# DLRM tower on 8 cores: inputs that arrive together laid side by side, 9 loads in place of 21

## The chip, the cores and the metric

The kernel runs on 8 cores of one Trainium2 chip, the same program on each, with 128 of the 1,024 samples per core. The time is device microseconds of the slowest core. The span is the time from the first to the last instruction of a core.

## The reference, cut to what matters

```python
e = stack([tbl_f[ids[:, f]] for f in range(39)], axis=1)      # 1024 x 39 x 16
z0 = einsum('bid,bjd->bdij', e, e)                            # layer 0: all pairs of fields
cur0 = relu(z0 @ W0)                                          # 39*39 -> 128
next_h, direct0 = split(cur0, 2)                              # 64 and 64
z1 = einsum('bid,bjd->bdij', e, next_h)
cur1 = relu(z1 @ W1)                                          # 39*64 -> 128
h = concatenate([sum_d(direct0), sum_d(cur1), dense_ctx])     # 208
h = relu(h @ W_top1 + b_top1); h = relu(h @ W_top2 + b_top2)
y = h @ W_top3
```

Embedding rows of 39 tables are fetched by id, go through two layers of a compressed interaction network (products of pairs of fields, weighted sums), and the sums over the embedding width go through a small MLP.

## The kernel before, in words

Columns are (sample, embedding element). A core's 128 samples are worked in five stages: two halves of the first quarter (256 columns each), then three quarters of 512 columns. For every stage there are groups of up to four tiles: TensorE replicates rows of the fields by matmuls with 0/1 selection matrices (`replicate`, L437, L460, L476, L491), VectorE multiplies them with the copies of the fields or with the hidden rows (`product`, L367), and TensorE adds the products, weighted, into PSUM (`weigh`, L534). The order of the 35 groups is written out by hand in `GROUPS`; layer 0 of a stage comes ahead of its layer 1, and stages overlap.

Loads: SyncE issues all plain loads on one queue, in program order (L225 to L244): identifiers and offsets (20 KB each), the selection matrices for the first two stages (512 KB), the two pieces of layer 0's weights (410 KB each, 117 partitions), a second selection matrix (192 KB), then layer 1's weights in five pieces of 256 KB. Ahead of the second of the five pieces SyncE waits for the first five gathers (L235). Ahead of the selection matrices for later stages (L239) it waits for the next five gathers; the inputs of the MLP follow (L244).

VectorE adds identifiers and offsets to row numbers (L399), which release GpSimd's 40 gathers (L253, one row of 64 bytes for each of 128 partitions). Layer 0's weights are symmetric pairs: VectorE waits for both pieces and adds them (L402). Only then, in program order, it takes up the gathered rows of the first stage, splits them into three bf16 parts and transposes them (`split`, L342 to L350), which releases TensorE's copy and replication (L437). Before that TensorE runs eight warm-up matmuls on the selection matrices once they are in (L557 to L560). ScalarE rounds layer 1's weights (`w1_high_piece`, L282) at group 5, VectorE takes the remainders. TensorE waits for piece `part` of layer 1's weights at the groups of the first stage (L521). The MLP at the end (L567 to L589) waits for all eight of its inputs.

Of the kernel before, what the change touches and what calls it, by code (L numbers as in the profile page):

```python
# [10 lines left out]
F32 = mybir.dt.float32  # L11
# [129 lines left out]
TOP_LOADS = 8  # L141
# [3 lines left out]
def program(nc, dense_t, ids, offsets, table, w0_a, w0_b, w1, sel_half, sel1_half, sel0, sel1,  # L145
            wt1, bt1, wt2, bt2, wt3, y):
    with ExitStack() as ctx:
        def sb(name, shape, dt):
            return ctx.enter_context(nc.sbuf_tensor(name, shape, dt))
# [4 lines left out]
        def sem(name):  # L154
            return ctx.enter_context(nc.semaphore(name))

        w0_sb, w0_t = sb("w0_sb", [K0, C0, L], F32), sb("w0_t", [K0, C0, L], F32)
        w1_sb = sb("w1_sb", [P, PAIRS, LANES, L], F32)
        w1_high, w1_low = sb("w1_high", [P, PAIRS, LANES, L], F32R), sb("w1_low", [P, PAIRS, LANES, L], F32R)
        wt1_cur, wt1_dir = sb("wt1_cur", [L, H1], F32), sb("wt1_dir", [HID + DENSE, H1], F32)  # L160
        wt2_sb, wt3_sb = sb("wt2_sb", [P, H1 // P, H2], F32), sb("wt3_sb", [P, H2 // P], F32)
        bt1_sb, bt2_sb = sb("bt1_sb", [P, H1 // P], F32), sb("bt2_sb", [P, H2 // P], F32)
# [4 lines left out]
        sel0_sb, sel1_sb = sb("sel0_sb", [P, C0 + 1, P], BF16), sb("sel1_sb", [P, PAIRS, P], BF16)  # L167

        ids_sb, offsets_sb = (sb(name, [P, QUARTERS, PER_LANE], I32) for name in ("ids_sb", "offsets_sb"))
# [27 lines left out]
        w1_in = [sem(f"w1_in_{p}") for p in range(PAIRS)]  # L197
# [27 lines left out]
        @block.sync  # L225
        def _(sp):
            for dst, src in ((ids_sb[:, :, :], ids), (offsets_sb[:, :, :], offsets)):
                sp.dma_start(dst, src).then_inc(ids_in, 16)
            sp.dma_start(sel_half_sb[:, :, :, :], sel_half).then_inc(sel_half_in, 16)
            for dst, src in ((w0_sb[:, :, :], w0_a), (w0_t[:, :, :], w0_b)):  # L230
                sp.dma_start(dst, src).then_inc(w0_in, 16)
            sp.dma_start(sel1_half_sb[:, :, :], sel1_half).then_inc(sel1_half_in, 16)
            for p in range(PAIRS):
                if p == 1:
                    sp.wait_ge(rows_in[0], 16 * HALF_TURNS)  # L235
                sp.dma_start(w1_sb[:, p, :, :], w1[:, p, :, :]).then_inc(w1_in[p], 16)
# [38 lines left out]
        def _(act):  # L275
# [52 lines left out]
        def _(dve):  # L328
# [104 lines left out]
        def _(pe):  # L433
# [7 lines left out]
            def copy(b):  # L441
# [10 lines left out]
                pe.wait_ge(sel_in, 32)  # L452
# [57 lines left out]
            def weigh(g):  # L510
# [9 lines left out]
                if layer and b == 0:  # L520
                    pe.wait_ge(w1_in[part], 16)  # L521
# [150 lines left out]
```

## Time and profile before

| | us |
|---|---|
| median of 3 runs | 153.75 |
| lowest, highest | 153.29, 154.19 |
| the profiled execution's own time | 153.93 |
| its span (slowest core, core 1) | 152.1 |
| spans of the eight cores | 148.1 to 152.1 |
| TensorE busy, core 1 | 127.4 (84%) |
| VectorE busy, core 1 | 92.3 (61%) |
| GpSimd busy, core 1 | 68.1 (45%) |

Rows of a timeline give the start, the duration, the engine and line, the work (output<-input), how many instructions were merged, and in brackets the idle time of the engine ahead of it with what ended it. "SPq" is SyncE's queue: these rows are the issues of transfers, not the transfers. The program's names appear without numbers (w_sb is w0_sb or w1_sb, w_t is w0_t). PEclk is the granted TensorE clock, 1.00 being full speed; the DMA share is the mean busy share of the core's 16 DMA engines.

### The profile page before, as it was taken

Reading aid. Unit: us, or ns where it says so; the run is one execution under the profiler, and the core shown is the slowest. Engines: PE = TensorE matmul, PEld = TensorE weight load, DVE = VectorE, ACT = ScalarE, POOL = GpSimd, SP = SyncE. Lnnn points to the kernel's source line nnn. Section 1 sums busy time; section 2 is a strip of 40 time slices with the busy share of each in tenths; the row PEclk is TensorE's granted clock in tenths of the full one; section 3 lists DMA queues with packets and bytes.
Section 4 is the critical chain, followed back from the end, with each engine's and each line's share of the span. In section 5 each row is a group of like instructions: output and inputs, shape, how many; then the busy total and the mean of one; then the engine's idle time right before and its main releaser. Section 6 shows DMA issues by size and latency. Waiting matters only on the chain.

```text
span 152.1 us, 1337 instructions; the slowest of 8 cores (148.1 to 152.1 us)
## 1 busy us (share of the span) xinstructions
PE 127.4 (84%) x503; PEld 69.5 (46%) x503; DVE 92.3 (61%) x108; ACT 32.9 (22%) x54; POOL 68.1 (45%) x57
## 2 busy tenths in 40 slices
PE   0080689499999779974999999698999999999984
PEld 0020357386676443541444345244543554556572
DVE  0007351347997875399755589976766697966140
ACT  3000100901101100320300264223022823323031
POOL 0677440244544257352534766066006825767000
PEclk9999556779999999999699999999999999999999
DMA  4882837300000001000000000000000000000000
GB/s 27 222 238 50 250 116 126 128 4 9 4 4 2 2 6 8 9 2 2 4 4 4 4 0 0 0 0 4 0 0 0 0 0 0 0 0 4 0 2 0
DMA packets 3996, 4.71 MB, mean 31 GB/s; under 512 B 1611, under 2 KB 2524, under 8 KB 3990
## 3 DMA queue, kind: packets, MB, share of 16 engines
q1 hardware_dynamic: 2710, 4.30, 10.7%
q0 software_dynamic: 1280, 0.33, 3.0%
q8 instruction: 4, 0.07, 0.2%
q14 instruction: 2, 0.02, 0.0%
HBM read 4.63 MB, written 0.00 MB: 30 GB/s over the span
## 4 chain that ended last, share of the span: by engine, by line
PE 39%; DVE 10%; issue 2%; ACT 2%; DVEq 0%
PE acc L534 23%; DVE z L367 6%; PE acc L552 3%; PE acc L550 3%; PE acc L551 3%; PE rep L491 2%; PE rep L476 2%; PE acc L582 1%; DVE parts L346 1%; PE rep L576 1%; DVE top_cur L421 1%; DVE top_dir L386 1%; ACT z_high L287 1%; PE acc L547 1%; DVE z_high L381 0%
## 5 line engine op out<-in xcount | busy, mean ns | idle before, releaser
L534 PE MATMUL acc<-z,w_sb 128*128 128x256 f32 (+4 forms) x214 | 84.7, 524 | 0.0
L367 DVE TENSOR_TENSOR z<-rep,hidden 128x1024 f32<-128x1024 f32 x40 | 47.4, 1216 | 22.4 <-PE rep L491 10.4
L253 POOL DMA_INDIRECT gathered<-table,rows_at x40 | 40.2, 1004 | 45.6 <-DVE z L367 33.7
L534 PEld LDWEIGHTS acc<-z,w_sb 128*128 128x128 f32 (+2 forms) x214 | 40.5, 202 | 20.7 <-issue 13.4
L270 POOL TENSOR_TENSOR z_low<-z,z_high 128x1024 fp32r<-128x1024 f32 (+1 forms) x13 | 27.8, 2135 | 26.6 <-ACT z_high L287 26.5
L287 ACT ACTIVATE z_high<-z 128x1024 fp32r<-128x1024 f32 (+1 forms) x18 | 15.3, 865 | 53.4 <-DVE z L367 53.4
L367 DVE TENSOR_TENSOR z<-rep,x_copies 117x1024 f32<-117x1024 f32 (+2 forms) x16 | 16.9, 1087 | 14.6 <-PE rep L437 5.5
L550 PE MATMUL acc<-z_high,w_high 128*128 128x512 f32 x25 | 16.2, 649 | 0.0
L559 PE MATMUL rep<-sel_half_sb 128*128 128x512 bf16 x8 | 3.6, 631 | 8.2 <-DMA sel_half_sb<-sel_half 8.2
L552 PE MATMUL acc<-z_low,w_high 128*128 128x512 f32 x25 | 9.8, 394 | 0.0
L551 PE MATMUL acc<-z_high,w_low 128*128 128x512 f32 x25 | 9.8, 392 | 0.0
L476 PE MATMUL rep<-x_parts,sel_sb 128*128 128x512 bf16 x21 | 5.6, 383 | 4.3 <-DVE z L367 4.3
L437 PE MATMUL rep<-x_half,sel_half_sb 128*128 128x256 bf16 x28 | 6.1, 386 | 3.3 <-DVE z L367 3.3
L296 ACT ACTIVATE hidden<-acc 64x512 f32<-64x512 f32 (+1 forms) x5 | 2.5, 499 | 28.3 <-PE acc L534 28.3
L491 PE MATMUL rep<-x_parts,sel_sb 32*128 32x512 bf16 x60 | 5.9, 384 | 2.3 <-DVE z L367 2.3
L491 PEld LDWEIGHTS rep<-x_parts,sel_sb 32*128 32x128 bf16 x60 | 1.5, 90 | 13.0 <-DVE z L367 9.6
L550 PEld LDWEIGHTS acc<-z_high,w_high 128*128 128x128 f32 x25 | 4.9, 195 | 4.3 <-issue 3.9
L551 PEld LDWEIGHTS acc<-z_high,w_low 128*128 128x128 f32 x25 | 4.7, 189 | 4.3 <-issue 3.9
L278 ACT ACTIVATE x_copies<-acc 117x512 f32<-117x512 f32 (+1 forms) x5 | 2.6, 510 | 18.5 <-issue 14.2
L437 PEld LDWEIGHTS rep<-x_half,sel_half_sb 128*128 128x128 bf16 x28 | 3.5, 132 | 5.3 <-DVE z L367 4.0
L476 PEld LDWEIGHTS rep<-x_parts,sel_sb 128*128 128x128 bf16 x21 | 1.7, 97 | 8.9 <-DVE z L367 6.1
L402 DVE TENSOR_TENSOR w_sb<-w_sb,w_t 117x896 f32<-117x896 f32 x1 | 1.1, 1092 | 7.5 <-issue 7.5
(49 smaller groups left out, 68.4 us busy)
## 6 DMA issues: line engine op xcount, KB each, us to landing
w_sb<-w SPq DMA_DIRECT2D x5, 256.0 KB
gathered<-table,rows_at POOLq DMA_INDIRECT x40
sel_half_sb<-sel_half SPq DMA_DIRECT2D x1, 512.0 KB, 6.5
wt_sb<-wt SPq DMA_DIRECT2D x1, 512.0 KB
w_sb<-w_a SPq DMA_DIRECT2D x1, 409.5 KB
w_t<-w_b SPq DMA_DIRECT2D x1, 409.5 KB
sel_sb<-sel SPq DMA_DIRECT2D x1, 256.0 KB
wt_cur<-wt SPq DMA_DIRECT2D x1, 256.0 KB
```

The costliest lines, as they stand in the source:

```text
L253: pool.indirect_dma_start(out=gathered[:, q, turn, :], out_offset=None, in_=table, in_offset=bass.IndirectOffsetOnAxis(ap=rows_at[:, q, tu ...
L270: pool.tensor_tensor(z_low[:, g % NZ, a:e, :], z[:, g % NZ, a:e, :], z_high[:, g % NZ, a:e, :].bitcast(F32), ALU.subtract)\
L287: nc.scalar.activation(z_high[:, g % NZ, a:e, :], z[:, g % NZ, a:e, :], ACT.Copy)\
L367: nc.vector.tensor_tensor(z[0:rows, g % NZ, a:e, 0:width], rep[0:rows, a:e, 0:width], over_tiles(other, e - a), ALU.mult).then_inc(prod_do ...
L437: last = nc.tensor.matmul(out, sel_half_sb[:, place, sel, 0:rows], half_of(x_half[:, half, :], place), start=(place == 0), stop=(place == ...
L476: last = nc.tensor.matmul(rep[:, j, :], sel0_sb[:, c, :], x_parts[:, b - HALVES, :], start=True, stop=True)
L491: last = nc.tensor.matmul(rep[:, j, :], sel1_sb[rows, part, :], x_parts[rows, b - HALVES, :], start=True, stop=True)
L534: last = nc.tensor.matmul(out, w, z[0:k, slot, j, 0:width], start=(part == 0 and j == whole[0]), stop=(final and not split and j == whole[ ...
L550: nc.tensor.matmul(out, w1_high[:, part, j, :], z_high[:, slot, j, :], start=False, stop=False)
L551: nc.tensor.matmul(out, w1_low[:, part, j, :], z_high[:, slot, j, :], start=False, stop=False)
L552: last = nc.tensor.matmul(out, w1_high[:, part, j, :], z_low[:, slot, j, :], start=False, stop=end)
L559: nc.tensor.matmul(rep[:, GROUP - 1, :], sel_half_sb[:, 0, 0, :], sel_half_sb[:, 0, 0:QCOLS // P, :].rearrange("k c m -> k (c m)"), start= ...
```

## The change

On the host, inputs that are loaded together are laid side by side in one array, and the kernel loads each such array with one transfer into one SBUF tensor; the old names become slices of it. Identifiers and offsets become `rows` (320 bytes per partition), the two pieces of layer 0's weights `w0` (7,168 bytes per partition), the two later selection matrices `sel` (416 KB), and seven of the MLP's eight inputs `top` (1.03 MB, with 48 rows of zeros to fill the partitions of one block). Layer 1's weights come in two transfers: piece 0 as before, pieces 1 to 4 in one of 1 MB, behind the same wait. Counts of semaphores follow. No compute instruction is added or removed.

```diff
-TOP_LOADS = 8
+TOP_LOADS = 2
+TOP_COLS = 2 * H1 + H1 // P * H2 + H2 // P + H1 // P + H2 // P
+TOP_SMALL = tuple((TOP_COLS - a, TOP_COLS - e) for a, e in ((8, 6), (6, 2), (2, 0)))
...
-        w0_sb, w0_t = sb("w0_sb", [K0, C0, L], F32), sb("w0_t", [K0, C0, L], F32)
+        w0_both = sb("w0_both", [K0, 2, C0, L], F32)
+        w0_sb, w0_t = w0_both[:, 0], w0_both[:, 1]
...
+        top_sb = sb("top_sb", [P, TOP_COLS], F32)
+        wt1_cur, wt1_dir = top_sb[:, 0:H1], top_sb[0:HID + DENSE, H1:2 * H1]
+        wt2_sb = top_sb[:, 2 * H1:2 * H1 + H1 // P * H2].rearrange("p (c n) -> p c n", n=H2)
+        wt3_sb, bt1_sb, bt2_sb = (top_sb[:, a:e] for a, e in TOP_SMALL)
...
+        sel_sb = sb("sel_sb", [P, C0 + 1 + PAIRS, P], BF16)
+        sel0_sb, sel1_sb = sel_sb[:, 0:C0 + 1], sel_sb[:, C0 + 1:]
+
+        rows_sb = sb("rows_sb", [P, 2, QUARTERS, PER_LANE], I32)
+        ids_sb, offsets_sb = rows_sb[:, 0], rows_sb[:, 1]
...
-        w1_in = [sem(f"w1_in_{p}") for p in range(PAIRS)]
+        w1_in = [sem(f"w1_in_{p}") for p in range(2)]
...
-            for dst, src in ((ids_sb[:, :, :], ids), (offsets_sb[:, :, :], offsets)):
-                sp.dma_start(dst, src).then_inc(ids_in, 16)
+            sp.dma_start(rows_sb[:, :, :, :], rows).then_inc(ids_in, 16)
             sp.dma_start(sel_half_sb[:, :, :, :], sel_half).then_inc(sel_half_in, 16)
-            for dst, src in ((w0_sb[:, :, :], w0_a), (w0_t[:, :, :], w0_b)):
-                sp.dma_start(dst, src).then_inc(w0_in, 16)
+            sp.dma_start(w0_both[:, :, :, :], w0).then_inc(w0_in, 16)
             sp.dma_start(sel1_half_sb[:, :, :], sel1_half).then_inc(sel1_half_in, 16)
-            for p in range(PAIRS):
-                if p == 1:
-                    sp.wait_ge(rows_in[0], 16 * HALF_TURNS)
-                sp.dma_start(w1_sb[:, p, :, :], w1[:, p, :, :]).then_inc(w1_in[p], 16)
+            sp.dma_start(w1_sb[:, 0, :, :], w1[:, 0, :, :]).then_inc(w1_in[0], 16)
+            sp.wait_ge(rows_in[0], 16 * HALF_TURNS)
+            sp.dma_start(w1_sb[:, 1:, :, :], w1[:, 1:, :, :]).then_inc(w1_in[1], 16)
             sp.wait_ge(rows_in[1], 16 * HALF_TURNS)
-            for dst, src in ((sel0_sb[:, :, :], sel0), (sel1_sb[:, :, :], sel1)):
-                sp.dma_start(dst, src).then_inc(sel_in, 16)
-            for dst, src in ((top_dir[HID:, :], dense_t), (wt3_sb[:, :], wt3),
-                             (bt1_sb[:, :], bt1), (bt2_sb[:, :], bt2),
-                             (wt1_cur[:, :], wt1[HID:HID + L, :]), (wt1_dir[0:HID, :], wt1[0:HID, :]),
-                             (wt1_dir[HID:, :], wt1[HID + L:, :]), (wt2_sb[:, :, :], wt2)):
+            sp.dma_start(sel_sb[:, :, :], sel).then_inc(sel_in, 16)
+            for dst, src in ((top_dir[HID:, :], dense_t), (top_sb[:, :], top)):
                 sp.dma_start(dst, src).then_inc(top_in, 16)
...
-                act.wait_ge(w1_in[p], 16)
+                act.wait_ge(w1_in[min(p, 1)], 16)
...
-            dve.wait_ge(ids_in, 32)
+            dve.wait_ge(ids_in, 16)
...
-            dve.wait_ge(w0_in, 32)
+            dve.wait_ge(w0_in, 16)
...
-                pe.wait_ge(sel_in, 32)
+                pe.wait_ge(sel_in, 16)
...
-                    pe.wait_ge(w1_in[part], 16)
+                    pe.wait_ge(w1_in[min(part, 1)], 16)
```

## Rows read from the trace of the kernel before

**Rows 1.** the page, part 4: the chain that ended last, by engine
```profile
PE 39%; DVE 10%; issue 2%; ACT 2%; DVEq 0%
```

**Rows 2.** busy time by stretch, core 1: start:end, length, engines, PEclk, DMA share, GB/s
```profile
45.00:140.00 95.00, 88.19 (x322) 43.40 (x320) 69.49 (x75) 23.94 (x34) 46.77 (x33) 0.98 0.03 2
```

**Rows 3.** timeline of core 1, start: start us, us, engine, line, work, idle before
```profile
1.19 0.41 SPq L228 DMA_DIRECT2D offsets_sb<-offsets  x1
1.64 0.42 SPq L229 DMA_DIRECT2D sel_half_sb<-sel_half  x1
2.11 0.50 SPq L231 DMA_DIRECT2D w_sb<-w_a  x1
2.65 0.38 SPq L231 DMA_DIRECT2D w_t<-w_b  x1
...
4.17 0.20 DVE L399 CUSTOM_DVE_ANT_0 rows_at<-ids_sb,offsets_sb 128x80 uint16<-128x80 uint16 x1 [3.03 <-DMA offsets_sb<-offsets]
4.65 1.09 POOL L253 DMA_INDIRECT gathered<-table,rows_at  x1 [4.20 <-DVE rows_at L399]
...
8.16 3.59 PE L559 MATMUL rep<-sel_half_sb 128*128 128x512 bf16 x8 [8.16 <-DMA sel_half_sb<-sel_half]
...
11.86 1.09 DVE L402 TENSOR_TENSOR w_sb<-w_sb,w_t 117x896 f32<-117x896 f32 x1 [7.49 <-issue]
...
13.44 0.36 DVE L342 CAST parts<-gathered 128x80 bf16<-128x80 f32 x1 [0.49 <-DMA gathered<-table,rows_at]
...
15.52 0.68 PE L437 MATMUL acc<-x_half,sel_half_sb 128*117 128x256 bf16 x2 [3.76 <-DVE x_half L350]
```

**Rows 4.** timeline of core 3, the same start
```profile
2.84 0.20 DVE L399 CUSTOM_DVE_ANT_0 rows_at<-ids_sb,offsets_sb 128x80 uint16<-128x80 uint16 x1 [1.70 <-DMA offsets_sb<-offsets]
...
11.30 1.09 DVE L402 TENSOR_TENSOR w_sb<-w_sb,w_t 117x896 f32<-117x896 f32 x1 [8.26 <-DMA w_t<-w_b]
...
14.96 0.68 PE L437 MATMUL acc<-x_half,sel_half_sb 128*117 128x256 bf16 x2 [4.50 <-DVE x_half L350]
```

**Rows 5.** busy time by stretch, core 1, two stretches of the loads
```profile
3.00:4.00 1.00, 0.00 (x0) 0.00 (x0) 0.00 (x0) 0.00 (x0) 0.00 (x0) 1.00 1.15 68
...
6.00:8.00 2.00, 0.00 (x0) 0.00 (x0) 0.00 (x0) 0.00 (x0) 1.72 (x2) 1.00 1.00 268
```

**Rows 6.** timeline of core 2, first work on gathered rows
```profile
13.21 0.23 DVE L342 CAST parts<-gathered 128x80 bf16<-128x80 f32 x1 [1.35 <-DMA gathered<-table,rows_at]
```

**Rows 7.** timeline of core 1, where the other loads are issued and used
```profile
13.36 1.74 SPq L236 DMA_DIRECT2D w_sb<-w  x4
...
19.80 0.80 SPq L239 DMA_DIRECT2D sel_sb<-sel  x2
...
22.77 0.71 DVE L350 STREAM_TRANSPOSE x_half<-parts 128x512 bf16<-128x512 bf16 x1
...
26.37 0.38 PE L437 MATMUL acc<-x_half,sel_half_sb 128*117 128x256 bf16 x2
...
28.05 2.69 ACT L282 ACTIVATE w_high<-w_sb 128x512 fp32r<-128x512 f32 x5
...
50.38 0.38 PE L453 MATMUL acc<-x_parts,sel_sb 128*117 128x512 bf16 x1
...
144.66 1.16 PE L572 MATMUL rep<-top_dir,wt_dir 80*128 80x128 f32 x8
```

**Rows 8.** the page, part 2: granted TensorE clock in 40 slices
```profile
PEclk9999556779999999999699999999999999999999
```

**Rows 9.** spans and mean granted clock of two cores
```profile
core 1: 152.1 us, clock 0.944
core 2: 148.1 us, clock 0.965
```

**Rows 10.** timelines of core 4 (first row) and of core 1 (second row)
```profile
21.32 5.49 PE L534 MATMUL acc<-z,w_sb 117*128 117x256 f32 x12
...
37.53 1.99 PE L534 MATMUL acc<-z,w_sb 128*128 128x256 f32 x8
```

More of the change, by code:

```diff
@@ L139, with program @@
 HIGH_W1_AT = 5
-TOP_LOADS = 8
+TOP_LOADS = 2
+TOP_COLS = 2 * H1 + H1 // P * H2 + H2 // P + H1 // P + H2 // P
+TOP_SMALL = tuple((TOP_COLS - a, TOP_COLS - e) for a, e in ((8, 6), (6, 2), (2, 0)))
 WARM_UP = 8
-def program(nc, dense_t, ids, offsets, table, w0_a, w0_b, w1, sel_half, sel1_half, sel0, sel1,
-            wt1, bt1, wt2, bt2, wt3, y):
+def program(nc, dense_t, rows, table, w0, w1, sel_half, sel1_half, sel, top, y):
     with ExitStack() as ctx:
@@ L155, in sem @@
             return ctx.enter_context(nc.semaphore(name))
-        w0_sb, w0_t = sb("w0_sb", [K0, C0, L], F32), sb("w0_t", [K0, C0, L], F32)
+        w0_both = sb("w0_both", [K0, 2, C0, L], F32)
+        w0_sb, w0_t = w0_both[:, 0], w0_both[:, 1]
         w1_sb = sb("w1_sb", [P, PAIRS, LANES, L], F32)
         w1_high, w1_low = sb("w1_high", [P, PAIRS, LANES, L], F32R), sb("w1_low", [P, PAIRS, LANES, L], F32R)
-        wt1_cur, wt1_dir = sb("wt1_cur", [L, H1], F32), sb("wt1_dir", [HID + DENSE, H1], F32)
-        wt2_sb, wt3_sb = sb("wt2_sb", [P, H1 // P, H2], F32), sb("wt3_sb", [P, H2 // P], F32)
-        bt1_sb, bt2_sb = sb("bt1_sb", [P, H1 // P], F32), sb("bt2_sb", [P, H2 // P], F32)
+        top_sb = sb("top_sb", [P, TOP_COLS], F32)
+        wt1_cur, wt1_dir = top_sb[:, 0:H1], top_sb[0:HID + DENSE, H1:2 * H1]
+        wt2_sb = top_sb[:, 2 * H1:2 * H1 + H1 // P * H2].rearrange("p (c n) -> p c n", n=H2)
+        wt3_sb, bt1_sb, bt2_sb = (top_sb[:, a:e] for a, e in TOP_SMALL)
         sel_half_sb = sb("sel_half_sb", [P, HALVES, C0 + 1, P], BF16)
         sel1_half_sb = sb("sel1_half_sb", [P, PAIRS + 1, P], BF16)
-        sel0_sb, sel1_sb = sb("sel0_sb", [P, C0 + 1, P], BF16), sb("sel1_sb", [P, PAIRS, P], BF16)
-        ids_sb, offsets_sb = (sb(name, [P, QUARTERS, PER_LANE], I32) for name in ("ids_sb", "offsets_sb"))
+        sel_sb = sb("sel_sb", [P, C0 + 1 + PAIRS, P], BF16)
+        sel0_sb, sel1_sb = sel_sb[:, 0:C0 + 1], sel_sb[:, C0 + 1:]
+        rows_sb = sb("rows_sb", [P, 2, QUARTERS, PER_LANE], I32)
+        ids_sb, offsets_sb = rows_sb[:, 0], rows_sb[:, 1]
         rows_at = sb("rows_at", [P, QUARTERS, PER_LANE], I32)
@@ L651 @@
     w1 = np.concatenate([w1, w1[-1:]]).reshape(LANES, PAIRS, P, L).transpose(2, 1, 0, 3)
-    shared = {
-        "offsets": by_turn(by_slot), "table": np.concatenate(tables),
-        "w0_a": w0[pair_a], "w0_b": w0[pair_b], "w1": w1,
-        "sel_half": sel_half, "sel1_half": sel1_half, "sel0": sel0, "sel1": sel1,
-        "wt1": a["W_top1"], "bt1": a["b_top1"].reshape(H1 // P, P).T,
-        "wt2": a["W_top2"].reshape(H1 // P, P, H2).transpose(1, 0, 2), "bt2": a["b_top2"].reshape(H2 // P, P).T,
-        "wt3": a["W_top3"].reshape(H2 // P, P).T,
+    wt1 = a["W_top1"]
+    wt1_dir = np.concatenate([wt1[0:HID], wt1[HID + L:], np.zeros((P - HID - DENSE, H1), np.float32)])
+    top = np.concatenate([
+        wt1[HID:HID + L], wt1_dir, a["W_top2"].reshape(H1 // P, P, H2).transpose(1, 0, 2).reshape(P, -1),
+        a["W_top3"].reshape(H2 // P, P).T, a["b_top1"].reshape(H1 // P, P).T, a["b_top2"].reshape(H2 // P, P).T],
+        axis=1)
+    shared = {
+        "table": np.concatenate(tables), "w0": np.stack([w0[pair_a], w0[pair_b]], axis=1), "w1": w1,
+        "sel_half": sel_half, "sel1_half": sel1_half, "sel": np.concatenate([sel0, sel1], axis=1), "top": top,
     }
@@ L662 @@
     dense = a["dense_ctx"].reshape(CORES, SAMPLES, DENSE).transpose(0, 2, 1)
-    maps = [{**shared, "ids": by_turn(ids[c]), "dense_t": np.ascontiguousarray(dense[c])}
+    offsets = by_turn(by_slot)
+    maps = [{**shared, "rows": np.stack([by_turn(ids[c]), offsets], axis=1), "dense_t": np.ascontiguousarray(dense[c])}
             for c in range(CORES)]
```

## The prediction

> **What bounds the kernel now.** I read the page's chain first [rows 1]: of the chain that ended last TensorE holds the largest share, 39%, and no DMA stands in that line. The busy times by stretch say why [rows 2]: from 45 to 140 us TensorE is busy 88.19 of 95 us while the DMA engines are at 0.03 of their time. So a transfer can cost time only ahead of that stretch. The timeline of the start [rows 3] shows that the first matmul on real data (L437) starts at 15.52 us, and that nearly all ahead of it hangs on loads: SyncE issues them one after another on one queue, VectorE makes the row numbers (L399) at 4.17, GpSimd gathers from 4.65, VectorE adds the two pieces of layer 0's weights (L402) only at 11.86, takes up the gathered rows (L342) at 13.44, and its transpose releases the copy at 15.52. From there on each stage waits for the one before it, so a shift of 15.52 should reach the end nearly whole. The same start on core 3 [rows 4] and the first gathered rows on core 2 [rows 6] tell how the two sides of that wait stand.
>
> The profiled execution is 153.93 us for a span of 152.1, so 1.83 us lie around the span; it is 0.18 above the median of the runs, 153.75. I take 1.83 as unchanged and subtract the gain from the median.
>
> **The change, part by part.**
>
> *Identifiers and offsets in one transfer.* The offsets are issued at 1.19 and the large selection load at 1.64 [rows 3]. Without the second issue everything behind it on SyncE's queue moves up by 0.45 us. That is the first term, 0.45. The one transfer has the same 40 KB, in 128 rows of 320 bytes in place of 256 of 160. The row sum at L399 started at 4.17 on core 1, 2.98 us after the offsets' issue, and at 2.84 on core 3, 1.65 after it [rows 3, 4]. Going out 0.45 earlier and landing like core 3's, the rows would be known at about 2.4 to 2.8 on every core, and the first gather would be issued up to 1.7 us sooner than 4.65.
>
> Does a late offsets transfer also delay the loads behind it? From 3 to 4 us core 1's DMA engines are full (1.15) and move only 68 GB/s, against 268 from 6 to 8 us [rows 5]: the first reads of a tensor are slow. Core 3, whose offsets came early, starts L402 at 11.30 against 11.86. The bound above is that difference, 0.56; below, nothing, since the cores differ in other ways too. I take 0.3, nearer the middle, as core 1 is the slowest core and the one to be mended.
>
> *Layer 0's weights in one transfer.* The issues at 2.11 and 2.65 become one [rows 3]. The queue is already full at this time, so an earlier issue of the second half buys nothing by itself, and the bytes (819 KB) are the same. What may go is a second start on a new tensor. The trace doesn't show it apart; the bounds are nothing and, from the slow stretch, one us less 68/268 of it, 0.75 us. I take 0.2, since the second piece's start lies behind other packets and is partly covered, as core 1's first large load was not. L402 waits for both pieces now, so joining them delays nothing.
>
> *Sum at the start:* 0.45 + 0.3 + 0.2 = 0.95 us off L402. L342 has to follow. On core 1 it comes 0.49 us after L402's end (11.86 + 1.09 + 0.49 = 13.44), and on core 2 it waits 1.35 [rows 3, 6], so on some cores gathered rows arrive after the weights. These rows arrive with the end of the same bulk, and their issue is earlier by more than 0.95; I let them follow in full.
>
> **Against a rule.** The row says 0.45 us from issue to issue, with the landings overlapping. The Trainium skill (DMA: Bandwidth & Descriptors, Rules for kernel authors) says that a transfer under 64 KB is mostly overhead and that small ones should be joined, and its section on the anatomy of one DMA puts the fixed part at about 2.0 us; estimated by that page, the offsets' transfer paid in series would give 2.0 in place of the first two terms.
>
> *Layer 1's weights, four pieces in one.* Piece 0 stays. SyncE issues the four others from 13.36 in 1.74 us [rows 7], after a wait for the first five gathers that stays too. One issue of 1 MB takes their place. It moves the same bytes; the first piece is known only when all have landed. Users: ScalarE's copies (L282) from 28.05 and TensorE's second group of layer 1 behind them, some 13 us later than the last issue, so the coarser wait is free. Cost 0. Were this cover gone, the price would be at most the load's length, 1 MB at 268 GB/s, 3.9 us.
>
> *Gathers six to ten share the engines with that load.* Their landing ends SyncE's wait before L239, which is issued at 19.80. The transpose of these rows ends at 22.77 + 0.71 = 23.48 and the copy that reads it runs at 26.37 [rows 7], so they can come 2.89 us late at least. Cost 0.
>
> *Selections in one, the top's seven weights in one.* Two issues become one (416 KB) and seven one, 1.03 MB with 96 KB of zero padding. First use of the selections is the copy at 50.38, of the top's weights the matmuls at 144.66 [rows 7], 30 and 120 us after the issue. Nothing waits on SyncE behind them but the store of the result. Cost 0, gain 0. The semaphore counts change, the instructions that wait don't.
>
> Total: 153.75 - 0.95 = **152.8 us**, 0.6% less. Its own range: gain 0.45 (first term only) to 0.45 + 0.56 + 0.75 = 1.76, that is 152.0 to 153.3.
>
> **The rivals.**
>
> *A. The gathers don't follow.* L342 is set by the gathered rows on core 2. Core 3 had its row numbers 1.33 us before core 1 and yet started its first copy only 0.56 earlier (14.96 against 15.52), just what L402 explains [rows 3, 4]. If the gathers land when they do now, L402 moves and L342 doesn't: 153.75 us. For it speaks core 2's row; against it, that the gathers' descriptors wait behind a bulk that itself ends earlier. Also within this case: other cores' clocks decide which core is slowest. Chance 0.16.
>
> *B. Larger rows hold the gathers up; slower.* Place: the five gathers of the first stage, between L253 and L342, where there is no slack. Weight rows grow from 3,584 to 7,168 bytes. At 268 GB/s an engine moves 16.75 GB/s, so one row takes 0.21 us now and 0.43 then. If each gather has to stand behind one row in full, five gathers lose 5 x 0.21 = 1.07 and the change is even; behind two, 2.15, for 153.75 - 0.95 + 2.15 = 154.95 us. It decides from 0.19 us per gather (0.95 / 5) on. Against it: the first gather of core 1 is issued at 4.65 and the whole set is in by 13.36 anyway, near the bulk's end, so the gathers run behind the bulk today. Chance 0.05. The Trainium skill (DMA: Bandwidth & Descriptors, Queues, rings and completion order) says that an engine changes between queues only after a whole packet, which is this rival's mechanism; no row here shows the size of a packet.
>
> *C. Fixed times in series.* If a transfer's 1.65 us (offsets, core 3) stood in the path twice, for the offsets and for the second piece of layer 0's weights, the gain would be 3.3: 150.45 us. Against it speaks the issue rhythm of 0.45 with landings that overlap. Chance 0.03. This is what the Trainium skill's rule on small transfers, named above, comes to; with its 2.0 us twice it would be 149.75, an estimate by that page.
>
> *D. The clock stays up.* The granted clock falls to 0.5 (1.2 GHz, from 2.4) about 15 us into the span and stays there for some 10 [rows 8], after TensorE idled 3.76 us between the eight warm-up matmuls and the first copy [rows 3]. Core 3 idled 4.50. Both ends of this gap move up by about as much, so I expect it unchanged. Were it to stay shorter on every core, the twelve matmuls that took 5.49 us would take 12/8 of 1.99, 2.99 [rows 10]: 2.5 us less, 150.3 us. It must happen on all eight, since the slowest counts; core 2 has a higher mean clock than core 1 and a span of 148.1 against 152.1 us [rows 9], and that doesn't help the time. Chance 0.04.
>
> **How the numbers follow.** The forecast has 0.72, A 0.16, B 0.05, C 0.03, D 0.04. A measurement of this kernel can tell some 0.5% from no change, that is 152.98 to 154.52. The forecast's range falls below 152.98 where the gain is over 0.77; of its 0.72 I give that 0.45, and 0.27 to the rest. Faster: 0.45 + 0.03 + 0.04 = 0.52. Same: 0.27 + 0.16 = 0.43. Slower: 0.05. The range holds the forecast's own range and A's 153.75, and a little below for runs like the lowest of before: 151.8 to 153.8, which leaves out B, C and D, 0.12, and some edges.
>
> **What would show it.** In the changed profile: the selection load issued near 1.2; row numbers known by 2.8 on all cores, with little spread; L402 on the slowest core near 10.9, L342 near 12.5, the first copy near 14.6; spans of 147 to 151. A is shown by a wait ahead of L342 that has grown by as much as L402 moved; B by gathers landing later than now; C by L402 before 9; D by a PEclk row without a low stretch. The forecast is wrong if L402 moves less than 0.4 us, or if the first copy moves and the end doesn't.

## The result, and the profile after

The changed kernel takes 152.82 us in the median of 20 runs (151.86 to 153.84), against 153.76 us for the kernel before (153.29 to 154.19). The ratio is 0.9942, 95% interval 0.9923 to 0.996: 0.6% faster, a small change, but clear of 1. In some executions the cores of one die run at a lower granted clock than those of the other; ratios leave these out, medians hold all runs, and the mean spans below leave out only runs over 1.5% above the fastest of their kernel in that session. The profiled execution took 152.15 us for a span of 150.3 us on core 2, so 1.85 us lie around the span, as before (1.83). The two profiled spans differ by 1.8 us, the medians by 0.94; the mean over the eight cores, which depends less on one core, went from 150.18 to 148.90 in the two profiles.

The page after: its span, the granted clock in 40 slices, and the chain that ended last by engine.

```profile
span 150.3 us, 1325 instructions; the slowest of 8 cores (146.7 to 150.3 us)
...
PEclk9997555999999999999599999999999999999999
...
PE 39%; DVE 10%; issue 2%; ACT 2%; DVEq 0%
```

The chain has the same shares as in [rows 1], and the low stretch of the clock is still there, as in [rows 8]. What moved lies ahead of the first matmul on real data. The timeline of the slowest core, core 2, answers to [rows 3]:

```profile
1.18 0.42 SPq L235 DMA_DIRECT2D sel_half_sb<-sel_half  x1
1.65 0.44 SPq L236 DMA_DIRECT2D w_both<-w  x1
...
2.69 0.20 DVE L399 CUSTOM_DVE_ANT_0 rows_at<-rows_sb 128x80 uint16<-128x80 uint16 x1 [1.55 <-DMA rows_sb<-rows]
3.17 1.09 POOL L253 DMA_INDIRECT gathered<-table,rows_at  x1 [2.73 <-DVE rows_at L399]
...
6.83 3.33 PE L559 MATMUL rep<-sel_half_sb 128*128 128x512 bf16 x8 [6.83 <-DMA sel_half_sb<-sel_half]
...
10.71 1.09 DVE L402 TENSOR_TENSOR w_both<-w_both 117x896 f32<-117x896 f32 x1 [7.82 <-DMA w_both<-w]
...
12.20 0.33 SPq L240 DMA_DIRECT2D w_sb<-w  x1
12.28 0.37 DVE L342 CAST parts<-gathered 128x80 bf16<-128x80 f32 x1 [0.47 <-DMA gathered<-table,rows_at]
...
14.38 0.68 PE L437 MATMUL acc<-x_half,sel_half_sb 128*117 128x256 bf16 x2 [4.21 <-DVE x_half L350]
```

The selection load is issued at 1.18 for 1.64. Row numbers are known at 2.69 for 4.17, the warm-up starts at 6.83 for 8.16, the weight sum (L402) at 10.71 for 11.86, the first work on gathered rows (L342) at 12.28 for 13.44 and the first copy at 14.38 for 15.52. The slowest core is another one than before, so these differences are no measure of the change. This table has the means over the eight cores of each profile, from the timeline of every core:

| mean of 8 cores, us | row numbers (L399) | weight sum (L402) | L342 | first copy (L437) | from first copy to the end | span |
|---|---|---|---|---|---|---|
| before | 3.84 | 11.04 | 12.83 | 14.82 | 135.36 | 150.18 |
| after | 2.85 | 10.36 | 12.01 | 14.03 | 134.87 | 148.90 |

The first copy comes 0.79 us sooner in the mean. The other 0.5 us of the two profiles' mean spans lie behind it and need not be the change's: what follows the first copy takes 132.2 to 136.7 us on the eight cores after, and took 132.9 to 136.6 before, by where each core's low stretches of the clock fall.

Two stretches of the loads on core 2 after, with the columns of [rows 5]:

```profile
2.00:3.00 1.00, 0.00 (x0) 0.00 (x0) 0.20 (x1) 0.02 (x1) 0.00 (x0) 1.00 1.14 59
...
6.00:8.00 2.00, 1.17 (x3) 0.43 (x4) 0.00 (x0) 0.00 (x0) 1.70 (x2) 1.00 0.98 301
```

On this core the slow first reads are still there: engines full (1.14) at 59 GB/s, a microsecond earlier than before. They are not there on every core. From 2 to 4 us, core 2 and below it core 3:

```profile
2.00:4.00 2.00, 0.00 (x0) 0.00 (x0) 0.20 (x1) 0.02 (x1) 0.82 (x1) 1.00 0.90 46
...
2.00:4.00 2.00, 0.00 (x0) 0.00 (x0) 0.20 (x1) 0.02 (x1) 0.80 (x1) 1.00 1.02 175
```

Four of the eight cores (1, 3, 4 and 6) move 175 to 241 GB/s in these 2 us, the others 45 to 75; before, all eight moved 44 to 110. The experiments show what this is worth. Then the loads of the later stages, with their size and the time from issue to landing:

```profile
top_sb<-top SPq DMA_DIRECT2D x1, 1028.0 KB, 7.1
w_sb<-w SPq DMA_DIRECT2D x1, 1024.0 KB, 6.1
...
sel_sb<-sel SPq DMA_DIRECT2D x1, 416.0 KB, 5.3
```

and, from the timeline of core 2, where they are issued and used, in answer to [rows 7]:

```profile
18.85 0.33 SPq L242 DMA_DIRECT2D sel_sb<-sel  x1
...
19.69 0.42 SPq L244 DMA_DIRECT2D top_sb<-top  x1
...
21.63 0.71 DVE L350 STREAM_TRANSPOSE x_half<-parts 128x512 bf16<-128x512 bf16 x1
...
26.21 0.63 PE L437 MATMUL acc<-x_half,sel_half_sb 128*117 128x256 bf16 x2
...
27.93 2.18 ACT L282 ACTIVATE w_high<-w_sb 128x512 fp32r<-128x512 f32 x4
```

```profile
48.59 0.38 PE L453 MATMUL acc<-x_parts,sel_sb 128*117 128x512 bf16 x1
```

```profile
142.91 1.16 PE L572 MATMUL rep<-top_dir,top_sb 80*128 80x128 f32 x8
```

Layer 1's weights, issued at 12.20, landed 6.1 us later at 18.3; their first user (L282) is at 27.93. The selections, issued at 18.85 and landed after 5.3, are used at 48.59, the top's inputs at 142.91. The second set of gathered rows is transposed by 21.63 + 0.71 = 22.34 and read at 26.21, so its slack grew from 2.89 to 3.87 us. None of these is a wait.

### The profile page after: what moved, and what is told of

It reads as the page before. It is cut to its first block, busy times and chain, and to the rows that moved or that the text cites. A ratio compares the mean times of both kernels' runs of the same rounds, so it can differ in the third digit from the quotient of the medians.

```text
span 150.3 us, 1325 instructions; the slowest of 8 cores (146.7 to 150.3 us)
## 1 busy us (share of the span) xinstructions
PE 126.7 (84%) x503; PEld 69.3 (46%) x503; DVE 92.4 (61%) x108; ACT 32.9 (22%) x54; POOL 68.2 (45%) x57
## 2 busy tenths in 40 slices
DMA packets 2458, 4.81 MB, mean 32 GB/s; under 512 B 910, under 2 KB 1695, under 8 KB 2196
## 3 DMA queue, kind: packets, MB, share of 16 engines
q1 hardware_dynamic: 1172, 4.40, 10.0%
## 4 chain that ended last, share of the span: by engine, by line
PE 39%; DVE 10%; issue 2%; ACT 2%; DVEq 0%
PE acc L534 24%; DVE z L367 6%; PE acc L550 3%; PE acc L552 3%; PE acc L551 3%; PE rep L491 2%; PE rep L476 2%; PE acc L582 1%; DVE parts L346 1%; PE rep L576 1%; DVE top_cur L421 1%; DVE top_dir L386 1%; ACT z_high L287 1%; PE acc L547 1%; DVE z_high L381 0%
## 5 line engine op out<-in xcount | busy, mean ns | idle before, releaser
L534 PE MATMUL acc<-z,w_sb 128*128 128x256 f32 (+2 forms) x144 | 55.0, 501 | 0.0
L534 PEld LDWEIGHTS acc<-z,w_sb 128*128 128x128 f32 (+1 forms) x144 | 25.9, 192 | 11.8 <-issue 7.3
L534 PE MATMUL acc<-z,w_both 117*128 117x512 f32 (+1 forms) x70 | 30.1, 571 | 0.0
L534 PEld LDWEIGHTS acc<-z,w_both 117*128 117x128 f32 x70 | 14.4, 218 | 8.8 <-issue 6.4
L437 PE MATMUL rep<-x_half,sel_half_sb 128*128 128x256 bf16 x28 | 5.2, 346 | 3.1 <-DVE z L367 3.1
L402 DVE TENSOR_TENSOR w_both<-w_both 117x896 f32<-117x896 f32 x1 | 1.1, 1093 | 7.8 <-DMA w_both<-w 7.8
```

The source lines that it names most:

```text
L437: last = nc.tensor.matmul(out, sel_half_sb[:, place, sel, 0:rows], half_of(x_half[:, half, :], place), start=(place == 0), stop=(place == ...
L534: last = nc.tensor.matmul(out, w, z[0:k, slot, j, 0:width], start=(part == 0 and j == whole[0]), stop=(final and not split and j == whole[ ...
```

## The experiments

All were timed in 5 rounds against the kernel before, on the same chip as it. "Mean span" is the mean over runs of the mean span of the eight cores, with 1.96 standard errors over the runs.

| kernel | median us | ratio to before, 95% interval | L402 | L342 | first copy | mean span |
|---|---|---|---|---|---|---|
| rows_only | 152.82 | 0.9962 (0.9933 to 0.9991) | 10.61 | 12.20 | 14.20 | 149.21 +- 0.30 |
| w0_only | 153.43 | 0.9984 (0.9953 to 1.0015) | 10.89 | 12.86 | 14.84 | 149.86 +- 0.31 |
| late_only | 153.32 | 0.999 (0.9959 to 1.0021) | 10.79 | 12.68 | 14.65 | 149.86 +- 0.38 |
| spare_load | 153.3 | 0.996 (0.9925 to 0.9995) | 10.83 | 12.44 | 14.48 | 149.50 +- 0.42 |
| spare_again | 153.16 | 0.9964 (0.9939 to 0.9988) | 10.45 | 12.22 | 14.27 | 149.78 +- 0.37 |
| rows_undone | 153.39 | 0.999 (0.9956 to 1.0025) | 10.76 | 12.62 | 14.66 | 149.65 +- 0.33 |
| sum_after_split | 152.43 | 0.9927 (0.9901 to 0.9953) | (13.93) | 12.08 | 14.06 | 149.09 +- 0.28 |
| loads_behind | 151.96 | 0.9899 (0.985 to 0.9947) | 9.72 | 10.93 | 12.97 | 148.31 +- 0.25 |
| split_and_behind | 151.99 | 0.9895 (0.985 to 0.9939) | (12.97) | 11.14 | 13.11 | 148.32 +- 0.38 |
| weights_behind | 152.93 | 0.9952 (0.9927 to 0.9976) | (17.30) | 10.77 | 12.81 | 148.81 +- 0.23 |
| warm_20 | 153.27 | 0.9963 (0.992 to 1.0006) | 10.21 | 11.95 | 14.05 | 147.61 +- 0.49 |

L402, L342 and first copy are means over the eight cores of one profile; in brackets the weight sum stands behind the split. The kernel before ran along: 153.46 us in the median beside rows_only, w0_only, late_only and spare_load, with a mean span of 150.01 +- 0.16; 153.64 beside rows_undone, sum_after_split, loads_behind and split_and_behind, 149.90 +- 0.29; 153.84 beside the others, 150.10 +- 0.18. The changed kernel's mean span is 149.02 +- 0.17 over its 20 runs.

### Which part carries it

**rows_only**: identifiers and offsets joined in the kernel before, all else as it was.

```diff
-            for dst, src in ((ids_sb[:, :, :], ids), (offsets_sb[:, :, :], offsets)):
-                sp.dma_start(dst, src).then_inc(ids_in, 16)
+            sp.dma_start(rows_sb[:, :, :, :], rows).then_inc(ids_in, 16)
```

> Only identifiers and offsets joined. Theory (the start of the bulk moves up): everything behind the offsets on SyncE's queue is issued 0.45 us sooner, row numbers known by 2.8 on all cores, the weight sum L402 0.45 to 0.75 us sooner in the mean of the eight cores (11.04 before), 153.0 to 153.3 us. Rival (the joining of layer 0's weights carries it): L402 within 0.2 of before, 153.7. Rival (the late loads carry it): 153.7.

Row numbers are known at 2.54 to 2.95, L402 comes 0.43 us sooner (10.61 for 11.04), the first copy is at 14.20 for 14.82, the mean span is 0.80 us shorter than before (149.21 against 150.01), the median 0.6 us shorter. In time that is the upper end of the theory, at L402 just short of its lower end; both rivals fall.

**w0_only**: the two pieces of layer 0's weights joined in the kernel before.

```diff
-            for dst, src in ((w0_sb[:, :, :], w0_a), (w0_t[:, :, :], w0_b)):
-                sp.dma_start(dst, src).then_inc(w0_in, 16)
+            sp.dma_start(w0_both[:, :, :, :], w0).then_inc(w0_in, 16)
```

> Only layer 0's two weight pieces joined. Theory: one first read of a new tensor less, L402 0.2 us sooner (0 to 0.4) in the mean of the eight cores, 153.5 us, not to be told from before. Rival (fixed time of a transfer in series): 1 us or more sooner, 152.7. Rival (longer rows hold up the gathers): L342 later than before, over 154.

L402 comes 0.15 us sooner in the mean, L342 and the first copy don't move (12.86 for 12.83, 14.84 for 14.82), the median is 153.43 for 153.46. So fixed times don't stand in series, and longer rows don't hold the gathers up. An effect of 0.2 us can't be told from none here: row numbers happened to come at 4.28 in this profile's mean, for 3.84 before.

**late_only**: the loads behind the first gathers joined, as in the change, in the kernel before.

```diff
-            for p in range(PAIRS):
-                if p == 1:
-                    sp.wait_ge(rows_in[0], 16 * HALF_TURNS)
-                sp.dma_start(w1_sb[:, p, :, :], w1[:, p, :, :]).then_inc(w1_in[p], 16)
+            sp.dma_start(w1_sb[:, 0, :, :], w1[:, 0, :, :]).then_inc(w1_in[0], 16)
+            sp.wait_ge(rows_in[0], 16 * HALF_TURNS)
+            sp.dma_start(w1_sb[:, 1:, :, :], w1[:, 1:, :, :]).then_inc(w1_in[1], 16)
...
-            for dst, src in ((sel0_sb[:, :, :], sel0), (sel1_sb[:, :, :], sel1)):
-                sp.dma_start(dst, src).then_inc(sel_in, 16)
+            sp.dma_start(sel_sb[:, :, :], sel).then_inc(sel_in, 16)
```

> Only the loads behind the first gathers joined: layer 1's pieces 1 to 4, the later selections, the top's inputs. Theory: nothing waits for them, start unchanged, 153.75 us within 0.3. Rival (part of the gain is here, by fewer issues or less traffic beside the first stages): 153.4 or less with an unchanged first copy.

The ratio is 0.999, with no change inside the interval. The median of 153.32 is below the 153.4 set for the rival, but the kernel before ran at 153.46 beside it, so the difference is 0.14 us. The profile's first copy is at 14.65, though nothing ahead of it differs from before (14.82), which tells how far the mean of eight cores wanders between two executions: about 0.2 us.

**rows_undone**: the changed kernel with identifiers and offsets in two transfers, the reverse of the first diff.

> The changed kernel with identifiers and offsets in two transfers again, all else joined. Theory (their joining carries four fifths of the gain): first copy 0.6 to 0.8 us later than in the changed kernel (14.03 in the mean of the cores), 153.4 to 153.6 us. Rival (it doesn't matter once layer 0's weights are joined): 152.8 us.

The start of its slowest core (core 0):

```profile
3.75 0.20 DVE L399 CUSTOM_DVE_ANT_0 rows_at<-ids_sb,offsets_sb 128x80 uint16<-128x80 uint16 x1 [2.62 <-DMA offsets_sb<-offsets]
...
11.67 1.09 DVE L402 TENSOR_TENSOR w_both<-w_both 117x896 f32<-117x896 f32 x1 [7.71 <-DMA w_both<-w]
...
13.21 0.40 DVE L342 CAST parts<-gathered 128x80 bf16<-128x80 f32 x1 [0.45 <-DMA gathered<-table,rows_at]
```

The first copy is 0.63 us later than in the changed kernel (14.66 for 14.03), the median 153.39, the ratio to before 0.999. From both sides the same: with the joining of 40 KB most of the gain is there (0.80 of 1.0 us of mean span), without it little (149.65 against 149.90 beside it, with 0.33 and 0.29 either way).

### How 40 KB bring it: an earlier queue, earlier gathers, or both

**spare_load** and **spare_again** (the same kernel twice): the changed kernel with a 20 KB load that nobody needs back in the offsets' old place.

```diff
             sp.dma_start(rows_sb[:, :, :, :], rows).then_inc(ids_in, 16)
+            sp.dma_start(spare_sb[:, :, :], spare).then_inc(spare_in, 16)
             sp.dma_start(sel_half_sb[:, :, :, :], sel_half).then_inc(sel_half_in, 16)
```

> The changed kernel with a 20 KB load of the offsets into an unused tensor put back where the offsets' load stood; nobody waits for it before the end. Theory (what counts is when the bulk behind it starts): row numbers stay early (2.7) but L402 is 0.45 to 0.75 us later than in the changed kernel (10.36 in the mean of the cores), 153.3 to 153.6 us. Rival (what counts is when the gathers are released): as the changed kernel, 152.8.

> The kernel of spare_load once more, since its interval reached from no gain to the whole gain. Theory (both matter, the queue's start and the early row numbers): mean span of the eight cores between before and the changed kernel, 149.4 to 149.8 us, 153.1 to 153.5 us. Rival (early row numbers alone): 149.0, 152.8. Rival (queue's start alone): 150.0, 153.6.

The slowest core of spare_load (core 5; lines are 4 further down from here on):

```profile
1.18 0.42 SPq L237 DMA_DIRECT2D spare_sb<-spare  x1
...
2.47 0.20 DVE L403 CUSTOM_DVE_ANT_0 rows_at<-rows_sb 128x80 uint16<-128x80 uint16 x1 [1.33 <-DMA rows_sb<-rows]
...
11.26 1.09 DVE L406 TENSOR_TENSOR w_both<-w_both 117x896 f32<-117x896 f32 x1 [8.58 <-DMA w_both<-w]
...
12.73 0.23 DVE L346 CAST parts<-gathered 128x80 bf16<-128x80 f32 x1 [0.38 <-DMA gathered<-table,rows_at]
```

Row numbers are as early as ever (2.47), yet the mean spans of 149.50 +- 0.42 and 149.78 +- 0.37 lie between the changed kernel's 149.02 and before's 150.0 to 150.1, and so do the first copies (14.48 and 14.27 between 14.03 and 14.82). Both runs together, 24 executions, are at 149.64 +- 0.28: the spare load gives back about 0.6 us of the 1.0, with some 0.3 either way. L402 came 0.47 us later than in the changed kernel in the first run, as expected, and only 0.09 in the second.

What is given back is not simply one issue of 0.45 us on every core. This table has the rate of the loads from 2 to 4 us and the means of the start, over all cores of the profiles named:

| profiles | cores | GB/s, 2 to 4 us | row numbers | L402 | L342 | first copy |
|---|---|---|---|---|---|---|
| before, w0_only, late_only, rows_undone | all 32 | 27 to 110 | 4.15 | 10.87 | 12.75 | 14.74 |
| spare_load, spare_again | all 16 | 30 to 52 | 2.57 | 10.64 | 12.33 | 14.37 |
| after, rows_only, warm_20 | 12 | 22 to 99 | 2.88 | 10.89 | 12.45 | 14.51 |
| after, rows_only, warm_20 | the other 12 | 175 to 241 | 2.62 | 9.90 | 11.66 | 13.68 |

With two small loads at the head of the queue none of 48 cores starts at the high rate. With one, four of eight do, in each of the eight profiles of such kernels, and always one of cores 0 and 1, one of 2 and 3, one of 4 and 5, one of 6 and 7. On these the weight sum comes 1.0 us sooner; on the other four it is where it was. So the second small load goes with a slow start of the bulk on all cores, where one small load leaves it on half of them. Why the rate is low, and why it is one core of each two, no run shows.

The earlier row numbers can be told apart as well. rows_undone and the spare kernels issue at the same times (0.74, 1.18, 1.65 and 2.11 us) and differ in whether the row numbers wait for the second small load. L342 is at 12.62 against 12.44 and 12.22, the first copy at 14.66 against 14.48 and 14.27, the mean span at 149.65 against 149.50 and 149.78: a few tenths at the first copy and nothing that can be told in the time. Where they do count is seen on core 0 of the kernel before, the end of the fifth gather's issue and L342:

```profile
9.96 0.95 POOL L253 DMA_INDIRECT gathered<-table,rows_at  x1 [0.30 <-issue]
...
12.34 0.23 DVE L342 CAST parts<-gathered 128x80 bf16<-128x80 f32 x1 [0.77 <-DMA gathered<-table,rows_at]
```

L342 comes 12.34 - (9.96 + 0.95) = 1.43 us behind it. In no profile here is this distance below 1.34. It is 1.34 to 1.58 on 11 of the 32 cores of the first row of the table: there the gathers ran at GpSimd's own pace of 1.21 to 1.25 us each, and late row numbers held them up. In the profile after it is 2.21 to 3.21 on all cores, so there they wait for something else, which the next experiments find.

### What gates the first work on gathered rows

**sum_after_split**: VectorE's weight sum behind the split.

```diff
-            dve.wait_ge(w0_in, 16)
-            nc.vector.tensor_tensor(w0_sb[:, :, :], w0_sb[:, :, :], w0_t[:, :, :], ALU.add).then_inc(w0_summed, 1)
             split(0)
+            dve.wait_ge(w0_in, 16)
+            nc.vector.tensor_tensor(w0_sb[:, :, :], w0_sb[:, :, :], w0_t[:, :, :], ALU.add).then_inc(w0_summed, 1)
```

> The changed kernel with VectorE's sum of layer 0's weights behind the split of the first gathered rows. Theory of the prediction (the weight sum L402 gates L342): L342 no longer waits for it and comes at the gathers' landing, up to 0.5 us sooner in the mean of the cores (12.01 in the changed kernel), the first copy 13.5 for 14.03, 152.3 to 152.8 us. Rival (the gathers alone gate L342, as SyncE's issue 0.08 us ahead of L342 on every core suggests): L342 stays within 0.15 of 12.01 and the time at 152.8. The sum itself fits into VectorE's idle 2.48 us ahead of the first product, so it costs nothing there.

Its slowest core (core 5), with SyncE's issue behind the wait for the first five gathers:

```profile
12.63 0.33 SPq L240 DMA_DIRECT2D w_sb<-w  x1
12.71 0.23 DVE L342 CAST parts<-gathered 128x80 bf16<-128x80 f32 x1 [9.88 <-DMA gathered<-table,rows_at]
...
14.56 1.05 DVE L403 TENSOR_TENSOR w_both<-w_both 117x896 f32<-117x896 f32 x1
```

L342 stays at 12.08 in the mean (12.01 in the changed kernel) though nothing stands ahead of it on VectorE. The rival is right: the gathers gate L342. The row was there to be read: SyncE waits for the same five gathers as L342, and its issue comes 0.08 us ahead of L342 on every core of both kernels, 13.36 and 13.44 in [rows 7] and [rows 3], 12.20 and 12.28 after. The median, 152.43, is lower than the changed kernel's 152.82, but the two intervals overlap.

**loads_behind**: the second selection matrix and piece 0 of layer 1's weights, 448 KB, behind that wait.

```diff
+            sp.wait_ge(rows_in[0], 16 * HALF_TURNS)
             sp.dma_start(sel1_half_sb[:, :, :], sel1_half).then_inc(sel1_half_in, 16)
             sp.dma_start(w1_sb[:, 0, :, :], w1[:, 0, :, :]).then_inc(w1_in[0], 16)
-            sp.wait_ge(rows_in[0], 16 * HALF_TURNS)
```

> The changed kernel with the second selection matrix and piece 0 of layer 1's weights (448 KB) issued behind the wait for the first five gathers. Theory (gathers land with the end of the bulk ahead of them): at 268 GB/s the bulk ends up to 1.6 us sooner; the gathers land sooner by 0.5 to 1.6, but L342 still stands behind the weight sum, so it gains 0.3 to 0.8: 152.0 to 152.5 us. Rival (gathers take the time that they take, whatever is loaded beside them): L342 unchanged, 152.8 us.

Core 0, its slowest:

```profile
10.71 1.09 DVE L402 TENSOR_TENSOR w_both<-w_both 117x896 f32<-117x896 f32 x1 [7.96 <-DMA w_both<-w]
11.40 0.35 SPq L238 DMA_DIRECT2D sel_half_sb<-sel_half  x1
11.72 0.22 DVE L342 CAST parts<-gathered 128x80 bf16<-128x80 f32 x1
```

L342 comes at 10.93 for 12.01, 1.08 us sooner and more than the 0.3 to 0.8 expected, and the time is 151.96 us, 1.0% below before (0.985 to 0.9947): the best kernel of the study together with the next. From six runs the ratio's interval still overlaps the changed kernel's (0.9923 to 0.996); the mean span doesn't (148.31 +- 0.25 against 149.02 +- 0.17). The gathers did stand behind bulk that nobody needed yet. On core 0 SyncE's wait for them now ends at 11.40, and L342 starts only when the weight sum ends, 10.71 + 1.09 = 11.80 (the trace has it at 11.72): here, for the first time, the sum is the later one.

**split_and_behind**: both edits.

> Both edits, the weight sum behind the split and the two loads behind the gathers. Theory: L342 at the gathers' landing with a bulk of 1.33 MB ahead, 10.5 to 11.2 in the mean of the cores, 151.3 to 152 us; if the shorter idle time between warm-up and first copy (2 to 3 us for 3.1 to 4.2) keeps the clock up on all cores, 3 us less still. Rival (weight sum and loads don't gate the gathers): 152.8 us.

L342 at 11.14, 151.99 us: no more than loads_behind, within the spread of single profiles. TensorE's idle time ahead of the first copy fell to 2.1 to 2.6 us, but the granted clock still went to 0.50 between 14 and 20 us on five of the eight cores and the extra 3 us did not come.

**weights_behind**: layer 0's weights behind the gathers too, their sum behind the first product.

```diff
             sp.dma_start(sel_half_sb[:, :, :, :], sel_half).then_inc(sel_half_in, 16)
+            sp.wait_ge(rows_in[0], 16 * HALF_TURNS)
             sp.dma_start(w0_both[:, :, :, :], w0).then_inc(w0_in, 16)
...
                 product(g)
+                if g == 0:
+                    dve.wait_ge(w0_in, 16)
+                    nc.vector.tensor_tensor(w0_sb[:, :, :], w0_sb[:, :, :], w0_t[:, :, :],
+                                            ALU.add).then_inc(w0_summed, 1)
```

> All of the bulk but the first selection matrix behind the first five gathers, layer 0's weights among it, and their sum behind the first product. Theory (the gathers are held up by the bulk loaded beside them): L342 at 10.0 to 10.5 in the mean of the cores for 10.93 in loads_behind, bounded now by GpSimd's rhythm of five gathers; what is gained there may be lost again, since weights and selection matrix now land at 15 to 16.5 and the next gathers stand behind 2.3 MB: 151.5 to 152.5 us. Rival (gathers don't care what is loaded beside them): L342 at 10.9.

Its slowest core (core 0):

```profile
10.94 0.23 DVE L342 CAST parts<-gathered 128x80 bf16<-128x80 f32 x1 [7.74 <-DMA gathered<-table,rows_at]
...
15.30 1.22 DVE L367 TENSOR_TENSOR z<-rep,x_copies 117x1024 f32<-117x1024 f32 x1 [2.48 <-PE rep L439]
...
18.45 1.09 DVE L406 TENSOR_TENSOR w_both<-w_both 117x896 f32<-117x896 f32 x1 [1.92 <-DMA w_both<-w]
...
19.59 1.22 PE L536 MATMUL acc<-z,w_both 117*128 117x256 f32 x2 [1.54 <-DVE w_both L406]
```

L342 gains only 0.16 us more (10.77), less than the theory's 10.0 to 10.5. It can't gain more this way: the fifth gather's issue ends at 9.32 in the mean, and L342 follows 1.35 to 1.55 us behind it on all eight cores, about as short as anywhere here. The weights now land too late: the sum starts at 18.45 after an idle wait, the first weighted matmuls (L536 here) at 19.59, 3.07 us behind the first product's end (15.30 + 1.22 = 16.52); in the changed kernel that distance is 1.32 (16.80 + 1.22 to 19.34). At 152.93 us (mean span 148.81 against 148.31) the gain of loads_behind is lost. How far loads can be pushed back is set by their first user.

### The clock ahead of the first copy

**warm_20**: the changed kernel with 20 warm-up matmuls.

```diff
-WARM_UP = 8
+WARM_UP = 20
```

> The changed kernel with 20 warm-up matmuls for 8, which fill TensorE's idle time of 3.1 to 4.2 us ahead of the first copy up to about 1 us. Theory (the long low stretch comes from that idle time): granted clock without a low stretch between 13 and 27 us on most cores, the twelve matmuls of the first stage near 3 us for 5.49, time from the first copy to the end 132 to 133 us for 134.87 in the mean, 150 to 151 us. Rival (the low stretch has another cause, such as the pauses of the first stage itself): as the changed kernel, 152.8 us.

Spans and mean granted clock of two cores, then the timelines of core 1 and of core 6: warm-up, first copy, the twelve matmuls of the first stage.

```profile
core 1: 145.9 us, clock 0.988
...
core 6: 150.1 us, clock 0.954
```

```profile
6.99 6.57 PE L559 MATMUL rep<-sel_half_sb 128*128 128x512 bf16 x20 [6.99 <-DMA sel_half_sb<-sel_half]
...
14.39 0.43 PE L437 MATMUL acc<-x_half,sel_half_sb 128*117 128x256 bf16 x2 [0.83 <-DVE x_half L350]
...
19.11 2.86 PE L534 MATMUL acc<-z,w_both 117*128 117x256 f32 x12
```

```profile
6.53 6.23 PE L559 MATMUL rep<-sel_half_sb 128*128 128x512 bf16 x20 [6.53 <-DMA sel_half_sb<-sel_half]
...
13.47 0.43 PE L437 MATMUL acc<-x_half,sel_half_sb 128*117 128x256 bf16 x2 [0.71 <-DVE x_half L350]
...
19.77 4.81 PE L534 MATMUL acc<-z,w_both 117*128 117x256 f32 x12
```

On seven cores the twelve matmuls take 2.86 us, on core 6 4.81. The mean span over the 12 runs falls to 147.61 us, 2.5 below before and 1.4 below the changed kernel, and yet the median is 153.27, no better than the changed kernel's 152.82. The profiled execution, 151.96 us, is the second fastest of the twelve. In it core 6 has the slowest span, 150.1 against 143.9 to 147.4 for the others, and in each of the 12 runs some core was at 150.0 us or above. So the theory holds for most cores and fails for the metric: the time is that of the slowest of eight. Nor is the idle time ahead of the first copy the whole cause: on core 6 it was 0.71 us, less than core 1's 0.83, and its granted clock fell to 0.50 all the same from about 17 us on, after a stretch in which TensorE was busy 1.38 of 4 us (13 to 17 us), the least of the eight cores, though core 2, at 1.51, kept its clock. Pauses of the first stage itself are what the rival named, and it is not excluded for the core that counts.

**behind_warm_16**: loads_behind with 16 warm-up matmuls.

> Second selection matrix and piece 0 of layer 1's weights behind the first gathers (as in loads_behind, 151.96 us, first copy 12.97), with 16 warm-up matmuls for 8. Theory: first copy unchanged within 0.3, the first stage at the high clock on all cores, 149 to 150.5 us. Rival: 152.0 us.

Inconclusive. Its 14 runs go from 149.26 to 163.53 us with a median of 152.56 and scatter too much for a ratio; the second lowest is 150.89. The mean span of all runs is 146.94 +- 0.89. The theory's time was reached once.

## Why the prediction was right, and where a step of it was not

- **The total.** 0.95 us was forecast off the median, 0.94 was measured; 152.8 against 152.82 us. The agreement is closer than the interval (0.9923 to 0.996, that is 0.6 to 1.2 us) can support, and partly luck: in the mean of the cores L402 moved 0.68 us, not 0.95, and L342 0.82.
- **First term, the queue moved up by 0.45.** The issue is at 1.18 for 1.64, as forecast. But L402 did not move by that on each core: it came about 1.0 us sooner on the four cores whose loads start at the high rate and not measurably sooner on the others (10.89 against 10.87).
- **Second term, 0.3 for a late offsets transfer.** The prediction took the low rate at the start for what the first reads of a tensor cost. In the changed kernel the same tensor comes first in bulk, and four cores read it at 175 to 241 GB/s; on the slowest core the low rate stayed. Terms one and two together, 0.75, are rows_only: 0.80 in the mean span, 0.6 in the median and in the first copy. Their sum is right in size, their split is not shown. Row numbers were expected at 2.4 to 2.8 on every core; they came at 2.63 to 3.50.
- **Third term, 0.2 for layer 0's weights.** L402 moved 0.15, L342 not at all. Neither 0.2 nor 0 is excluded by 0.9984 (0.9953 to 1.0015), and no run shows the second start on a new tensor that this term was taken from.
- **The costs taken as nothing.** late_only shows no difference that can be told from none, and the rows after show every load of the later stages landed 9 us or more ahead of its user. Right.
- **The step that failed: the gain was added up at L402 and L342 was let follow it.** The prediction saw that gathered rows come after the weight sum on some cores, yet worked out no term for them. sum_after_split showed that the gathers gate L342 on their own, on all eight cores; the sum and the gathers moved together because both hang on the end of the same bulk. With the sum as the cause loads_behind would have gained only what L402 moved, 10.36 to 9.72, and not 1.08 us at L342. The error cost nothing in the forecast, but it hid the larger gain: not only to start the queue earlier but to let it carry less ahead of the gathers.
- **Rival A** asked whether the gathers follow, and they are what leads. L342 moved by 0.82, more than L402's 0.68 (11.04 - 10.36), so they followed in full.
- **Rival B** did not happen: rows of 7,168 bytes, L342 12.86 for 12.83 in w0_only, while the packets of SyncE's queue fell from 2,710 before to 1,172 after, for 4.30 and 4.40 MB. **Rival C** did not: L402 never came before 9 in the changed kernel. The Trainium skill's rule that a transfer under 64 KB is mostly overhead (DMA: Bandwidth & Descriptors, Rules for kernel authors) points to the right pair of transfers here, since the two of 20 KB carried the gain. The fixed part of about 2.0 us that the Trainium skill gives for the path of GpSimd's transfers (DMA: Bandwidth & Descriptors, Anatomy of one DMA) did not appear in the time on SyncE's queue, which changed by 0.6 to 0.8 us with that pair.
- **Rival D**'s price was right for the twelve matmuls, 2.86 us where 2.99 was estimated, and too low for a core as a whole: the four cores of warm_20 that kept a granted clock of 1.000 need 129.7 to 130.6 us from the first copy to the end; in the changed kernel the eight cores need 134.87 in the mean, and core 5, with 1.000 too, 132.2. Its condition, all eight cores, is what warm_20 showed not to be met. In the profile after, core 5 has a mean clock of 1.000 and a span of 146.7 us, and that did nothing for the time.

## What to carry to other kernels

Joining loads paid here where a small transfer stands at the head of a queue behind which everything waits, and nowhere else that could be measured: the joining of two 20 KB loads brought about four fifths, and those of up to 1 MB behind slack nothing that could be told from none. A mean over cores can hide how a gain comes about: this one is a microsecond on half of the cores. Before shortening a queue, ask which of its loads is needed first and what shares the engines with it; moving 448 KB behind the first gathers took another 0.7 us off the mean span (149.02 to 148.31), where all the joining had brought 1.0. When two waits end close together, look for another engine that waits for only one of them: its wake-up time tells which was last.

## What the runs showed of the hardware that was not expected

- After two small loads the bulk starts at a low rate on every core (27 to 110 GB/s from 2 to 4 us, on 48 cores of 48); after one, at 175 to 241 GB/s on exactly one core of each of the pairs 0 and 1, 2 and 3, 4 and 5, 6 and 7, in eight profiles of eight. The cause is not known.
- GpSimd's issues of gathers of 128 rows of 64 bytes follow each other in 1.21 to 1.25 us, and the first work on five of them never began less than 1.34 us behind the end of the fifth issue, in 14 profiles.
- What follows the first copy takes 132 to 137 us on the cores of one execution of the same program, by where each core's low stretches fall. With the first stage's twelve matmuls at full pace on seven cores of eight, the time of the slowest core stayed where it was (warm_20).
- In slices that the page marks with 9 (90% or more of the granted clock), the warm-up matmuls of 512 columns follow each other in 0.45 us (eight in 3.59 us); with twenty in a row the later ones are faster (twenty in 6.23 to 6.57 us, so the last twelve in about 0.22 to 0.25 us each), and the copy behind them takes 0.43 us for two matmuls in place of 0.68. The first matmuls of an execution run at about half the pace of later ones, and the granted clock of the page doesn't show that. It lasts beyond the warm-up: core 5 of the changed kernel has a granted clock of 1.00 throughout, and its first two weighted matmuls, at 19.44, take 1.06 us; in warm_20 they take 0.60.
- A gather issue of GpSimd that began while VectorE's weight sum ran ended 0.81 to 0.83 us after the sum's end, on all eight cores before and on six after: it took 0.96 to 1.81 us in place of 0.94 to 0.95. On the two other cores after, an issue that had begun 0.09 and 0.20 us ahead of the sum took 0.94 and 0.95 us beside it. None of the first five gathers was among the slowed ones, so it cost nothing here.
